# Graph 2's first gather levels in node order, its lists sorted by TensorE, new orders of slots 0 to 3

**Profiler page.** One profiled execution on the slowest core, in us unless ns is written; L12 is line 12 of the kernel. 1 busy time (PEld: TensorE's weight loads), 2 busy tenths in 40 slices (PEclk: granted clock), 3 DMA queues, 4 the chain that ended last, 5 costly groups with the idle time before them and its releaser, 6 DMA issues.

```text
span 1245.8 us, 28227 instructions
## 1 busy us (share of the span) xinstructions
PE 1020.3 (82%) x10526; PEld 379.8 (30%) x10526; DVE 817.0 (66%) x2946; ACT 797.7 (64%) x1014; POOL 738.8 (59%) x741
## 2 busy tenths in 40 slices
PE   0136587588994979999999999999999999999774
PEld 0022331133321423343334332433343324333222
DVE  7856887768878477888788877886365525232424
ACT  1221257577863767788778877787768766876551
POOL 4776677557777777777777777777777720000000
PEclk9555889899997989999999999999999999999996
DMA  6533336516332524362426342632252210000000
GB/s 192 165 70 106 92 104 162 148 45 144 116 91 70 149 80 131 97 137 78 135 94 137 83 134 83 146 80 76 59 83 64 72 45 26 15 7 10 10 1 18
DMA packets 95153, 110.72 MB, mean 89 GB/s; under 512 B 17080, under 2 KB 75968, under 8 KB 94976
## 3 DMA queue, kind: packets, MB, share of 16 engines
q1 hardware_dynamic: 68352, 62.67, 16.6%
q0 software_dynamic: 22816, 44.61, 16.1%
q10 hardware_dynamic: 3808, 1.19, 0.4%
HBM read 91.10 MB, written 12.85 MB: 83 GB/s over the span
## 4 chain that ended last, share of the span: by engine, by line
PE 58%; ACT 13%; DVE 10%; POOL 8%; issue 7%; DMA 3%; DVEq 0%; POOLq 0%; ACTq 0%; SPq 0%
PE sc L1680 20%; ACT probs L1479 12%; PE cb L1700 11%; PE sc L1684 7%; PE m L1743 4%; PE m L1751 4%; POOL nb_low L715 3%; POOL nb_low L693 3%; PE m L1610 2%; PE m L1587 2%; DMA nb_low<-h_rows,lsorted 2%; PE sc L1722 1%; PE m L1730 1%; PE m L1615 1%; DVE cand L834 1%
## 5 line engine op out<-in xcount | busy, mean ns | idle before, releaser
L1479 ACT ACTIVATE probs<-sc 128x1024 f32<-128x1024 f32 x512 | 496.6, 1023 | 249.8 <-PE sc L1684 244.2
L693 POOL DMA_INDIRECT nb_low<-h_rows,lsorted x474 | 474.4, 1001 | 167.4 <-issue 132.1
L1700 PE MATMUL cb<-probs,va 128*17 128x512 f32 x2048 | 272.2, 604 | 3.8 <-issue 3.2
L1680 PE MATMUL sc<-q_near,k_g 32*128 32x512 f32 x1024 | 147.1, 644 | 32.2 <-ACT probs L1479 28.0
L1680 PE MATMUL sc<-q_far,k_g 32*128 32x512 f32 x1024 | 149.8, 655 | 21.3 <-ACT probs L1479 20.7
L1020 DVE TENSOR_REDUCE agg<-nb_low 128x128 f32<-128x1024 f32 (+10 forms) x58 | 96.0, 1654 | 70.1 <-DMA nb_low<-h_rows,lsorted 47.2
L1684 PE MATMUL sc<-barred,negident 32*32 32x512 bf16 x4096 | 112.2, 388 | 0.0
L834 DVE MAX8 cand<-keys 128x8 f16<-128x128 f16 x512 | 105.3, 279 | 2.2
L715 POOL DMA_INDIRECT nb_low<-h_rows,first_lists x80 | 80.9, 1011 | 40.1 <-issue 23.2
L1471 ACT ACTIVATE barred<-m 128x512 bf16<-128x512 f32 x128 | 73.4, 608 | 41.9 <-PE m L1615 41.9
L1684 PEld LDWEIGHTS sc<-barred,negident 32*32 32x32 bf16 x4096 | 35.3, 88 | 197.9 <-issue 197.9
(11 more groups left out here) (179 smaller groups left out, 1382.7 us busy)
## 6 DMA issues: line engine op xcount, KB each, us to landing
adj_t<-in_adj_dram SPq DMA_DIRECT2D x64, 512.0 KB
nb_low<-h_rows,lsorted POOLq DMA_INDIRECT x474
xh<-in_x_dram SPq DMA_DIRECT2D x8, 512.0 KB, 5.3
h_rows<-xh SPq DMA_DIRECT2D x8, 512.0 KB
hl<-h_rows SPq DMA_DIRECT2D x8, 512.0 KB
x<-in_x_dram SPq DMA_DIRECT2D x16, 256.0 KB
out_dram<-h2T SPq DMA_DIRECT2D x16, 256.0 KB
ag<-pooled_rows SPq DMA_DIRECT2D x7, 512.0 KB, 4.2
```

The costliest lines, as they stand in the source:

```text
L693: pool.indirect_dma_start(out=dst, out_offset=None, in_=h_rows[0:(f + 1) * (N + 1), :], in_offset=bass.IndirectOffsetOnAxis(ap=lsorted[:, ...
L1479: nc.scalar.activation(probs[:, i % 2, 2 * pair:2 * pair + 2, :], sc[:, 2 * pair:2 * pair + 2, :], ACT.Exp, scale=SCALE).then_inc(s_probs, 1)
L1680: nc.tensor.matmul(sc[:, a, :], k[part, :], q[part, :], start=True, stop=False)
L1700: last = nc.tensor.matmul(cb[a * SPAN:a * SPAN + VW, :], va[:, u % 2, a, kt, :], probs[:, i % 2, a, :], start=(kt == 0), stop=(kt == T - 1))
```

**Starting point.**

| | before |
|---|---|
| median of 3 runs | 1246.66 us (1246.11 to 1247.69) |
| profiled execution, its time | 1247.57 us |
| its span in the profile | 1245.8 us |
| TensorE busy | 1020.3 us (82%) |
| VectorE busy | 817.0 us (66%) |
| ScalarE busy | 797.7 us (64%) |
| GpSimd busy | 738.8 us (59%) |
| mean granted clock of TensorE | 0.936 |

**Reference program.**

```python
def _L0_gnn_ref(A, X, W, b):
    mask = A != 0
    scores = jnp.where(mask, pri, neg_inf)
    vals, idx = jax.lax.top_k(scores, S)          # S = 25, lowest neighbour first
    valid = vals > neg_inf
    feats = jax.vmap(lambda x, i: x[i])(X, idx)
    feats = jnp.where(valid[..., None], feats, neg_inf)
    agg = feats.max(axis=2)
    degree = mask.sum(axis=-1)
    agg = jnp.where((degree <= S)[..., None], jnp.maximum(agg, 0.0), agg)
    h = jnp.concatenate([X, agg], axis=-1)
    return jax.nn.relu(jnp.einsum('bnf,fo->bno', h, W) + b)

h = jnp.maximum(_layernorm(x), 0.0)
x = x + _L0_gnn_ref(adj, h, L0_gnn_W, L0_gnn_b)
h = jnp.maximum(_layernorm(x), 0.0)
x = x + _L1_gnn_ref(h, adj, ...)   # qkv, masked softmax attention, ln1, ffn, ln2
```

**Change tried.**

`AHEAD` becomes 3, with 3 levels of graph 2 gathered in node order (24 gathers, held to steps 20 to 27), and graph 2's lists go through TensorE's sort in place of GpSimd's scatter and load. Their maxima are taken in two reductions (`pool_third`) into `ag`, and joined (`join_first(2)`) with the pooled rows, which come back into `hl`. Graph 1's test of crowded lists keeps its place, graph 2's moves from step 19 to 22, its counts from 21 to 23, its sort stands at 25; graphs 3 to 5 have new steps for theirs. `PACE_2` to `PACE_4` and `SCATTER_PACE` are new. Slots 0 to 3 of VectorE and slots 1 to 3 of the DMA queue, which had the common loop from slot 2 on, are written out in new orders; those of slots 2 and 3, the mask steps, and bank choices are left out of the diff below.

```diff
-PACE_2 = [(25, 3, 0, 31), (32, 3, 1, 35), (35, 3, 1, 38), (38, 3, 1, 41), (41, 3, 1, 43), (43, 3, 1, 45), (45, 3, 2, 47), (49, 3, 0, 50)]
-PACE_3 = [(19, 4, 0, 24), (24, 4, 0, 26), (27, 4, 0, 29), (29, 3, 0, 31), (32, 3, 0, 34), (35, 3, 1, 37), (38, 3, 0, 39), (43, 3, 2, 45)]
+PACE_2 = [(28, 3, 0, 33), (33, 3, 0, 36), (35, 3, 0, 38), (38, 3, 0, 40), (40, 3, 0, 42), (42, 3, 0, 44), (44, 3, 0, 45), (45, 3, 0, 46)]
+PACE_3 = [(23, 3, 0, 29), (29, 3, 0, 33), (33, 3, 0, 37), (37, 3, 0, 40), (40, 3, 0, 43), (43, 3, 0, 46), (46, 3, 0, 48), (50, 3, 0, 52)]
+PACE_4 = [(20, 3, 0, 26), (26, 3, 0, 30), (30, 3, 0, 34), (34, 3, 0, 37), (37, 3, 0, 40), (40, 3, 0, 43), (43, 3, 0, 45), (48, 3, 0, 50)]
...
-SCATTER_PACE = {2: 20, 3: 47}
+SCATTER_PACE = {3: 50, 4: 80, 5: 109}
...
-AHEAD = 2
-SORT_BANK = (2, 1)
+FIRSTS = (FIRST, FIRST, 3)
+AHEAD = len(FIRSTS)
+LAG = 2
+SORT_BANK = [(2, 1), (2, 1), (2, 2)]
...
-RANK_AT = {0: (-2, 3, 7, 8), 1: (0, 0, 2, 4), 2: (0, 19, 21, None), 3: (1, 11, 12, None)}
...
+RANK_AT = {0: (-2, 3, 7, 8), 1: (0, 0, 2, 4), 2: (0, 22, 23, 25), 3: (1, 15, 16, None), 4: (2, 10, 12, None), 5: (3, 5, 8, None)}
...
-    return {0: (5, 21, 25), 1: (22, 23, 27)}.get(f, (20, 21, 25))
+    return {0: (5, 21, 25), 1: (22, 23, 26)}.get(f, (20, 21, 25))
...
-        def first_slots(t):
-            return nba[:, t // 2 % 2, t % 2 * FIRST:(t % 2 + 1) * FIRST, :]
+            return (y, h2[:, 1, :, :], ag)[f]
+
+        def pooled_back(f):
+            return hl if f == 2 else ag
+
+        def first_slots(f, t):
+            k = FIRSTS[f]
+            if f == 2:
+                return nba[:, t // TH, t % TH * k:(t % TH + 1) * k, :]
+            return nba[:, t // 2 % 2, t % 2 * k:(t % 2 + 1) * k, :]
...
-            def first_paced(t, k):
-
-                return 2 * ((FIRST * t + k - EARLY_FIRSTS) // 3)
+                return 2 * (STEPS * (r - 1 - LAG) + SCATTER_LATE + (t + 1) // 3)
+
+            def first_paced(f, t, k):
+
+                return 2 * (20 + (FIRSTS[f] * t + k) // 3 if f == 2 else (FIRSTS[f] * t + k - EARLY_FIRSTS) // 3)
...
                 def gather_first(f, t):
 
                     pool.wait_ge(s_first_lists, TH * f + t // 2 + 1)
-                    if t >= 4:
+                    if f == 2:
+                        pool.wait_ge(s_pooled, T * f - 1 + t // TH)
+                    elif t >= 4:
                         pool.wait_ge(s_first_pooled, firsts(f) + t - 3)
                     elif f:
                         pool.wait_ge(s_pooled, T * f - 1 + t // 2)
-                    for k in range(FIRST):
-                        if f and first_paced(t, k) > 0:
-                            pool.wait_ge(s_scores, first_paced(t, k))
-                        pool.indirect_dma_start(out=first_slots(t)[:, k, :], out_offset=None, in_=h_rows[0:(f + 1) * (N + 1), :],
+                    for k in range(FIRSTS[f]):
+                        if f and first_paced(f, t, k) > 0:
+                            pool.wait_ge(s_scores, first_paced(f, t, k))
+                        pool.indirect_dma_start(out=first_slots(f, t)[:, k, :], out_offset=None, in_=h_rows[0:(f + 1) * (N + 1), :],
...
                     if f < AHEAD:
                         for t in range(T):
                             gather_first(f, t)
+                        if f == 2:
+                            beta2(0)
...
-                    if f == 1:
+                    if 0 < f < AHEAD:
                         send(f, T - 2)
                         send(f, T - 1)
+                    if f == AHEAD - 1:
                         scatter_lists(f + 1)
                         beta2(f - 1)
-                    if f:
+                    if f >= AHEAD - 1:
                         if f + 1 < B:
-                            if f == 1:
-                                pool.wait_ge(s_turned, T)
-                            for k in range(AGGS) if f > 1 else ():
+                            for k in range(AGGS):
                                 pool.wait_ge(s_pooled_out[k], 16 * T // AGGS * (f - 1))
                             load_lists(f + 1)
...
+                def pool_third(half):
+
+                    dve.wait_ge(s_aT_ready, 4)
+                    tiles = range(half * TH, (half + 1) * TH)
+                    for t in tiles:
+                        dve.wait_ge(s_pool[t], 16 * (tile_landings(1, t) + FIRSTS[2]))
+                    rows_in = nba[:, half, 0:TH * FIRSTS[2], :].rearrange("p (t k) c -> p t c k", t=TH)
+                    nc.vector.tensor_reduce(ag[:, half * TH:(half + 1) * TH, :], rows_in, AX.X, ALU.max).then_inc(s_first_pooled, 1)
 
                 def join_first(f):
 
-                    dve.wait_ge(s_first_pooled, firsts(f) + T)
+                    dve.wait_ge(s_first_pooled, firsts(f + 1))
                     if f:
-                        dve.wait_ge(s_ag_in, 16)
+                        dve.wait_ge(s_ag_in, 16 * f)
                     else:
                         dve.wait_ge(s_aT_sb, 2)
                         dve.wait_ge(s_turned, T)
                     for h in range(2):
                         k = slice(h * TH, (h + 1) * TH)
                         if f:
-                            nc.vector.tensor_tensor(ag[:, k, :], ag[:, k, :], first_maxima(f)[:, k, :], ALU.max).then_inc(s_first_pooled, 1)
+                            nc.vector.tensor_tensor(ag[:, k, :], pooled_back(f)[:, k, :], first_maxima(f)[:, k, :], ALU.max).then_inc(s_joined, 1)
...
                     first_norm(2)
                     pool_first(1, 6)
                     lists_of_pair(2, 0)
+                    first_lists(2, 0)
                     pool_tile(1, 0)
                     list_tile(2, 2)
                     list_tile(2, 3)
                     pool_tile(1, 1)
                     merge_pair(2)
+                    first_lists(2, 2)
...
+                    first_lists(2, 6)
                     wide_maxima(0, 1)
                     context(0, 1)
+                    join_first(1)
                     crowded_tiles(2)
                     make_lists(2)
                     list_ranks(2)
-                    join_first(1)
+                    linear(1)
+                    sorted_lists(2)
+                    bias_ahead(1)
+                    pool_third(0)
+                    largest(1, 0)
+                    largest(1, 1)
+                    pool_third(1)
+                    largest(1, 2)
+                    largest(1, 3)
+                    products(1)
+                    context(0, 2)
+                    flag(1)
                     first_norm(3)
-                    linear(1)
                     list_tile(3, 0)
                     list_tile(3, 1)
                     merge_pair(0)
-                    context(0, 2)
-                    bias_ahead(1)
-                    largest(1, 0)
-                    largest(1, 1)
+
+                def second_slot():
+                    wide_maxima(1, 0)
                     list_tile(3, 2)
-                    largest(1, 2)
-                    largest(1, 3)
-                    products(1)
-                    flag(1)
+                    context(0, 3)
+                    pool_tile(2, 0)
                     list_tile(3, 3)
                     merge_pair(2)
-
-                def second_slot():
-                    wide_maxima(1, 0)
-                    low_levels(2)
-                    pool_tile(2, 0)
+                    pool_tile(2, 1)
                     list_tile(3, 4)
-                    context(0, 3)
+                    residual(0, (0, 1))
+                    pool_tile(2, 2)
                     list_tile(3, 5)
-                    pool_tile(2, 1)
+                    pool_tile(2, 3)
                     merge_pair(4)
-                    residual(0, (0, 1))
                     list_tile(3, 6)
-                    pool_tile(2, 2)
+                    pool_tile(2, 4)
                     list_tile(3, 7)
                     find_crowded()
+                    pool_tile(2, 5)
+                    add_input(0, 0)
                     merge_pair(6)
-                    pool_tile(2, 3)
                     context(1, 0)
+                    pool_tile(2, 6)
                     crowded_tiles(3)
                     make_lists(3)
-                    pool_tile(2, 4)
+                    pool_tile(2, 7)
+                    finish(0, 0)
+                    wide_maxima(1, 1)
+                    add_input(0, 1)
                     list_ranks(3)
-                    list_tile(4, 0)
-                    add_input(0, 0)
-                    first_norm(4)
-                    finish(0, 0)
-                    pool_tile(2, 5)
-                    list_tile(4, 1)
-                    merge_pair(0)
-                    wide_maxima(1, 1)
-                    pool_tile(2, 6)
-                    add_input(0, 1)
-                    list_tile(4, 2)
+                    join_first(2)
                     finish(0, 1)
                     context(1, 1)
-                    pool_tile(2, 7)
```

(158 more changed lines are left out.)

143 lines of the change are left out of this document (109 added, 34 removed).

**Effect.** The kernel now needs 3.5% more time.

The kernel after takes 1290.52 us (median of 9 runs, against 1246.39 us for the kernel before beside it): a ratio of 1.0354, with a 95% interval of 1.0339 to 1.0369. It is 44.1 us slower; the forecast was 22 us faster. The profiled execution took 1292.79 us and has a span of 1291.0 us. One of the nine runs took 1541.45 us at a granted clock of 0.66; it and one run of the kernel before, of 1312.67 us, are left out of the ratio as slow runs.

What follows compares the result with a forecast made beforehand. TensorE was taken to starve in slots 0 and 1 and to be full from 498 on. 33 us back, less some 5 us of added work and 6 us in slot 2, made net 22 us: 1224.5 us, range 1208 to 1243.

Steps and rivals of the forecast that it cites:

- slots 0 and 1 would give 33 us: TensorE's gains in slots 0 and 1: 15 us at 374 to 405, 6 at 436 to 467, 3 for clock, 9 in slot 0.
- 5 for added work: Sorting compares and matmuls and two reductions, added by the change: some 5 us, partly on the path.
- the 9 us forecast for slot 0: Slot 0: 9 us back, as the crowded test moves to step 22 and graph 3's norm behind the linear layer.
- graph 2 would be pooled 30 us earlier: Eight scatters and a load dropped, 24 gathers moved into GpSimd's idle time at steps 20 to 27: pooled 30 us earlier.
- 15 of the 17.5 us idle at 374 to 405: TensorE's idle time at 374 to 405, begun by a 10.1 us wait for graph 2's pooled rows: 15 us back.
- The hole at 436 to 467: TensorE's idle 7.5 us there, put down to VectorE holding graph 2's projections behind a gather of graph 3: 6 us back.
- Whatever TensorE gains before that point should end up in the total: TensorE is full at clock 1.00 from 498 on, so gains before 498 should all reach the total.
- The larger giveback is slot 2 ... I count 6 us: Slot 2: graph 4's scatters and graph 3's last gathers, held to steps 82 and 83, delay pooled rows needed at 84; 6 us.
- The way to a slower kernel that was named: VectorE's new order and late gates stall slots 2 and 3 over 20 us each, slot 0 gains nothing: 1262 us; slower 0.13.

**Why the prediction was wrong.**

The forecast was 22 us faster, 1224.5 us; measured were 1290.52 us, 44.1 us slower.

The main cause is the new written-out order of slots 2 and 3 on VectorE and the DMA queue, with the list work that slot 1 leaves to them. With graph 2's part kept, those orders undone and GpSimd's gathers and scatters of graphs 3 to 5 held to their old steps, the kernel took 1246.04 us beside 1244.25 us for the kernel before; with those orders alone in the kernel before, graph 2 on its old path, it took 1295.46 us. So they cost 51 us by themselves; with graph 2's part in and the old holds of graphs 3 to 5 it is 1284.95 us, 36 us more (each against the kernel before beside it) than without them. The way it works is read from the traces: GpSimd has two buffers for the low levels of its gathers and may go on only when VectorE has reduced a tile. Before, it stands idle for 4.9 us over graphs 3 and 4 together, and it needs 120 to 127 us a graph, about what TensorE needs for a slot (124.2 to 124.8 us). So idle time that is added to it comes out in TensorE's time once its lead is used up. After, it stands idle for 57 us in those two graphs, because reductions stand in VectorE's order behind pieces that wait for other engines and behind list tiles: the low levels of graph 4 (the first 13 of its first tile), for instance, are reduced at 592, step 95, where they were reduced at 549, step 85. With the orders undone it is 545, with the orders alone 595. TensorE waits in turn for GpSimd's pooled rows and for the crowded tests, and steps 85, 117 and 132 take 21.2, 16.8 and 18.5 us in place of 3.5 each. The Trainium skill, page "PSUM — Partial Sum Buffer", section "Engine vs sequencer instructions", calls the queues of ScalarE, VectorE and GpSimd strict FIFO; the trace agrees: with the holds at their old steps GpSimd stood for 20.2 us before a gather of graph 4 and went on 0.75 us after the reduction of the low levels, though VectorE had done pieces of the lists of graph 5 in between.

Point by point:

- The prediction said that slots 0 and 1 would give 33 us, less 5 for added work. TensorE reached step 64 20.3 us earlier, but about half of that isn't graph 2's doing. With graph 2's part kept and the new orders undone step 64 came 10.5 us earlier; with the new orders alone it came 10.0 us earlier, because slot 1 then leaves list work to slot 2, where it has to be done all the same. So of the 28 us forecast some 10 were there. Of the 9 us forecast for slot 0, where the crowded test moves from step 19 to 22, the kernel after had 9.9 at step 20 and 5.6 at step 32, as TensorE met a new wait of 4.9 us for graph 1's pooled rows on the way to step 23. (These are single profiled executions; in eight kernels with the same slot 0, step 32 starts between 289.0 and 294.2 us.)
- It said that graph 2 would be pooled 30 us earlier and give back 15 of the 17.5 us idle at 374 to 405. GpSimd sent its last tile at 372 in place of 399, but their load began only 14.2 us earlier (at 388.16 in place of 402.38), because they come back into the buffer that holds graph 2's own rows until TensorE has turned those, at 387.4 to 388.1. From step 49 to step 54 the kernel after gained 10.7 us. This mechanism is right, with 10.7 us in place of 15. The hole at 436 to 467, where 6 us were counted, lies at steps 54 to 64. There the new orders alone gained 9.8 us, and graph 2's part alone lost 6.8, so the 7.8 us that the kernel after gained there are put down to list work put off.
- "Whatever TensorE gains before that point should end up in the total" is the step that failed first. It took a full TensorE after 498 as a sign that nothing else binds there. But GpSimd was as full: its pooled rows for graph 3 landed at 526 for a use near 543, a lead of 16 us that didn't grow, as graph 3's gathers began at 401 before and at 404 after. VectorE binds as well: even with the orders undone, 17.3 us of lead at step 54 were 4.4 us at step 84, with TensorE waiting 9.6 us for VectorE's maxima and 4.2 us for a crowded test, and the kernel took 1.8 us more than the kernel before. Under the new orders part of a gain does reach the end: with the orders in and the old holds, graph 2's part takes the kernel from 51 us above the kernel before (1295.46 beside 1244.25) to 38 us (1284.95 beside 1247.06).
- "The larger giveback is slot 2 ... I count 6 us" is the term that was mis-sized: slots 2, 3 and 4 gave back 65.5 us. It also named the wrong cause, the gathers and scatters of graphs 3 to 5 held to late steps. With all those put back to their old steps the kernel took 1284.95 us; 5.6 us of 44 were theirs. The new orders of VectorE and the queue had no term in the sum at all: its 5 us of added work were for the sort and two reductions, and no price was set for a reduction that comes late to the engine that waits for it.
- The way to a slower kernel that was named, new orders and late gates stalling slots 2 and 3 by over 20 us each, is in its main part what happened: the orders rather than the gates did it, in three slots (24.0, 25.4 and 16.1 us), although slot 0 gained, and the total came out 28 us above the 1262 us named for it. It was given too small a chance.

What stays open: which entries of the new orders cost how much. Moving single ones didn't help: the low levels of graphs 3 and 4 earlier took 6.5 us more, graph 4's last tile earlier 0.8 us less in one run, graph 3's ranks earlier on top of the first 2.5 us more, which is within the intervals. In each the idle time went mostly to other late tiles. Nor do the runs part VectorE's orders of slots 2 and 3 from the queue's, from the list tiles that slot 1 leaves undone, or from the steps of the ranks of graphs 4 and 5 and the norms of graphs 5 and 6, since these were put in and taken out together. That it works through the buffers that VectorE frees late is read from the traces and not shown by an edit of that alone.

**What to carry to other kernels.**

Where one engine issues the gathers and another frees their buffers, look at the issuing engine's idle time over the stretch, not at the bound engine alone: if it is near zero and its period is close to the slot's, as here, a reduction moved later in the other's order can be paid in the total. A lead gained in an early stretch is used up where another stream of the same period didn't gain it too; ask when the next unit's first transfer can start. When a stretch gets shorter, ask also which of its work was only put off. And when an order is written out anew, check each buffer's release against its time in the order before, ahead of counting the work that was added.

**What the runs showed of the hardware.**

The clock's part was smaller than it looked: the mean granted clock is 0.941 in the kernel that is slower by 3.5% and 0.936 before. But a long wait has its own tail: after the 15.7 us wait the next eight score matmuls took 2.02 us and those some six microseconds on 1.07, and the granted clock of the three holes' windows was 0.72, 0.78 and 0.72, where it was 1.00 in the kernel before.

Where GpSimd doesn't wait, its rate is that of issuing. A gather of 128 rows of 128 channels keeps it busy for 0.95 us, and the next starts 1.25 us after it (the median of 600 gathers is 947 ns in both traces, and the gap 0.30 us). So a GpSimd that is busy for 23.5 of 31 us hardly waits, and its 91 to 93 DMAs a graph, at 1.25 us each, make up 114 to 116 of its 120 to 127 us in the kernel before.
